# Token and gates carried in the scattered rows of a two-layer attention and expert kernel

**Profiler page.** One profiled execution on the slowest core, in us unless ns is written; L12 is line 12 of the kernel. 1 busy time (PEld: TensorE's weight loads), 2 busy tenths in 40 slices (PEclk: granted clock), 3 DMA queues, 4 the chain that ended last, 5 costly groups with the idle time before them and its releaser, 6 DMA issues.

```text
span 623.3 us, 7982 instructions
## 1 busy us (share of the span) xinstructions
PE 555.0 (89%) x2867; PEld 363.5 (58%) x2867; DVE 250.0 (40%) x701; ACT 208.1 (33%) x392; POOL 104.3 (17%) x142
## 2 busy tenths in 40 slices
PE   2999998988899997987989999992499999999995
PEld 1446555545788885753444445551367666676663
DVE  5466784642446443746456442510122121222111
ACT  1445533433447443354343623200011221212211
POOL 2302300223010202000000000277202111111111
PEclk9999998989899997589798989997699999999999
DMA  8300019942012312940000061031292211222111
GB/s 308 120 1 1 1 44 352 374 70 67 18 60 85 94 35 66 372 170 2 0 1 2 0 232 47 18 109 26 77 296 35 35 25 26 34 35 35 26 12 28
DMA packets 42894, 52.01 MB, mean 83 GB/s; under 512 B 9501, under 2 KB 36573, under 8 KB 42848
## 3 DMA queue, kind: packets, MB, share of 16 engines
q1 hardware_dynamic: 30320, 37.91, 18.9%
q0 software_dynamic: 4848, 6.73, 5.7%
q10 hardware_dynamic: 7680, 6.78, 3.5%
HBM read 39.04 MB, written 12.37 MB: 82 GB/s over the span
## 4 chain that ended last, share of the span: by engine, by line
PE 79%; DVE 7%; issue 5%; ACT 5%; POOL 2%; DMA 1%; ACTq 0%; DVEq 0%; POOLq 0%; another core or an unknown queue 0%
PE PS L1646 15%; PE PS L713 8%; PE PS L1671 8%; PE PS L724 7%; PE PS L741 6%; PE PS L1570 5%; PE PS L1447 4%; PE PS L1458 4%; PE PS L318 4%; PE PS L1581 4%; PE PS L298 4%; PE PS L1659 2%; PE PS L287 2%; DVE W L873 1%; PE PS L731 1%
## 5 line engine op out<-in xcount | busy, mean ns | idle before, releaser
L873 DVE TENSOR_REDUCE W<-PS 128x2 f32<-128x512 f32 x128 | 84.8, 687 | 68.3 <-PE PS L713 67.4
L713 PE MATMUL PS<-W 32*128 32x256 f32 x512 | 96.7, 429 | 6.8 <-ACT W L575 5.3
L1646 PE MATMUL PS<-W,PR 128*128 x304 | 99.2, 470 | 0.0
L724 PE MATMUL PS<-W 32*128 32x512 f32 x256 | 93.8, 665 | 2.0 <-ACT W L965 1.3
L713 PEld LDWEIGHTS PS<-W 32*128 32x128 f32 x512 | 63.8, 200 | 39.3 <-issue 18.7
L1646 PEld LDWEIGHTS PS<-W,PR 128*128 128x128 f32 x304 | 55.6, 192 | 31.2 <-issue 7.3
L1416 POOL DMA_INDIRECT scratch_x<-W,posi x24 | 23.3, 970 | 207.3 <-DVE posi L1384 156.3
L1671 PE MATMUL PS<-W,PR 128*128 x228 | 56.1, 388 | 0.7 <-DVE PR L1692 0.7
L2360 POOL DMA_INDIRECT out<-PR,slots x19 | 29.6, 1557 | 150.1 <-ACT PR L2306 145.8
L1671 PEld LDWEIGHTS PS<-W,PR 128*128 128x128 f32 x228 | 41.6, 189 | 15.0 <-issue 7.3
L1581 PE MATMUL PS<-W,PR 128*128 128x256 f32 (+1 forms) x96 | 26.4, 423 | 20.2 <-issue 16.8
(11 more groups left out here) (245 smaller groups left out, 682.4 us busy)
## 6 DMA issues: line engine op xcount, KB each, us to landing
W<-in_L_ffn_W SPq DMA_DIRECT2D x16, 512.0 KB, 9.1
W<-in_rguT SPq DMA_DIRECT2D x5, 1408.0 KB, 10.5
W<-in_rdT SPq DMA_DIRECT2D x5, 640.0 KB, 11.6
W<-in_mask SPq DMA_DIRECT2D x3, 1024.0 KB, 13.7
scratch_x<-W SPq DMA_DIRECT2D x1, 2816.0 KB, 18.0
W<-in_rguT ACTq DMA_DIRECT2D x2, 1408.0 KB, 10.7
VR<-scratch_x SPq DMA_DIRECT2D x19, 128.0 KB
PR<-scratch_x SPq DMA_DIRECT2D x16, 128.0 KB, 2.2
```

Of the source, the lines that this page charges most:

```text
L713: m = pe.matmul(PS[:, u % 3, q * FK:(q + 1) * FK], QT[r:r + 32, g, c:c + 128], KT[r:r + 32, g, b * FK:(b + 1) * FK], start=True, stop=True)
L724: pe.matmul(PS[:, 3 + u % 3, :], KT[r:r + 32, g, b * FK + kb * 128:b * FK + (kb + 1) * 128], QT[r:r + 32, g, 512 * b:512 * (b + 1)], start ...
L873: dve.tensor_reduce(NM[:, s % 2, q:q + 2, c], PS[:, u % 3, :].rearrange("p (q n) -> p q n", q=2), AX, ALU.max).then_inc(sem("m_free"), 1)
L1646: m = pe.matmul(PS[:, b0 + hf, 0:352], XS[:, r % 2, k, :], W[:, bass.ds(slot * SLOT + o, 352)], start=(k == 0), stop=(k == 1))
```

**Timings so far.**

| what | value |
|---|---|
| time, median of 3 runs (lowest, highest) | 624.0 us (622.48, 626.88) |
| the profiled execution, its time | 624.5 us |
| the profiled execution, its span | 623.3 us |
| TensorE busy | 555.0 us (89%) |
| VectorE, ScalarE, GpSimd busy | 250.0, 208.1, 104.3 us |
| chain that ended last: TensorE, VectorE, issue, ScalarE, GpSimd | 79%, 7%, 5%, 5%, 2% |
| 405 to 415 us: TensorE busy, granted clock | 9.80 of 10 us, 1.00 |
| 424 to 441 us: TensorE busy, granted clock | 0.47 of 17 us, 0.60 |
| 441 to 452 us: TensorE busy, granted clock | 7.54 of 11 us, 0.66 |
| 470 to 623 us: TensorE busy, granted clock | 146.53 of 153 us, 1.00 |

**Task.**

```python
x = x + attention0(layernorm(x), ctx)
x = x + ffn0(layernorm(x))            # 8 experts, one per token, times its gate
x = x + attention1(layernorm(x), ctx)
h = layernorm(x)
probs = softmax(h @ wr.T + rb)
scores, idx = top_k(probs, 2)
scores = scores / scores.sum(-1, keepdims=True)
w = sum(scores[..., None] * one_hot(idx, 7), -2)
out = silu(h @ sg.T) * (h @ su.T) @ sd.T           # shared expert, width 704
for e in range(7):
    out = out + w[..., e:e+1] * (silu(h @ rg[e].T) * (h @ ru[e].T)) @ rd[e].T
return x + out
```

**Change tried.** A row of layer 1 is 260 values wide instead of 256. The four more hold the token's number, the gate of its second expert, the difference of its two gates, and the number of its first expert. The table in DRAM, its 16 scatters and its read are gone; VectorE takes token and gate of each tile out of the loaded rows (`take_slots`), and the next load into that buffer waits for it. The layer-1 list has a DRAM array of its own, with its own padding write of 22 tiles. In layer 0, GpSimd computes only the factors of batch 0's rows, and VectorE and ScalarE normalise two row tiles each.

```diff
@@ places in DRAM and the padding
-    ws = nc.dram_tensor("scratch_whose", [TILES1 * 128, 2], F32).ap()
+    xs1 = nc.dram_tensor("scratch_rows", [TILES1 * 128, ROW1], F32).ap()
...
-        sp.dma_start(ws.rearrange("(t p) c -> p t c", p=128), nobody[:, :].unsqueeze(1).to_broadcast([128, TILES1, 2])
-                     ).then_inc(sem("wz"), 16)
+        sp.dma_start(xs1.rearrange("(t p) c -> p t c", p=128),
+                     RB[1][:, 0, 0:ROW1].unsqueeze(1).to_broadcast([128, TILES1, ROW1])).then_inc(sem("wz"), 16)
...
-        experts_sp(TILES1)
+        experts_sp(TILES0)
@@ pool_norm: GpSimd computes only the factors of the rows
-        for i, (dst, src) in enumerate(pairs):
-            pool.tensor_scalar(dst, src, MV[:, c0 + i, 0:1], NW[:, 2, c0 + i:c0 + i + 1], ALU.subtract, ALU.mult
-                               ).then_inc(sem(mark), 1)
+        settle_pool(p, pool.tensor_tensor(t, MV[:, c0:c0 + n, 0], y, ALU.mult))
+        pool.tensor_scalar(NW[:, 4, c0:c0 + n], t, -1.0, None, ALU.mult).then_inc(sem(mark), 1)
@@ act_step
             if l == 0 and s == 4 and i == 6:
-                act_xt("close0", (6, 7), 0)
+                act_xt("close0", (6,), 0)
+            if l == 0 and s == 6 and i == 3:
+                act.wait_ge(sem("deviations"), 1)
+                for j in (2, 3):
+                    normal_act("rows0_0", j, OB[:, 0, j, :], X[:, j, :]).then_inc(sem("rows"), 1)
@@ fast_dve
+        def rows_early():
+            for _ in range(4):
+                yield
+            dve.wait_ge(sem("deviations"), 1)
+            for j in (0, 1):
+                normal_dve("rows0_0", j, OB[:, 0, j, :], X[:, j, :]).then_inc(sem("rows"), 1)
+                yield
...
-            late = aggregates(v, COLUMN["rows0_0"], rows_of(0)) if s == 5 else empty
+            late = aggregates(v, COLUMN["rows0_0"], rows_of(0)) if s == 5 else rows_early() if s == 6 else empty
             dve_step(0, s, v, late)
+            if s == 4:
+                dve_xt("close0", 0)
+            whole(late)
@@ choose_experts, gates1: the first expert and the gates into the rows
+        for b in range(NB):
+            dve.tensor_copy(OB1[b][:, :, R_FIRST], rs[:, 2, 4 * b:4 * b + 4]).then_inc(*v.up())
...
-        dve.tensor_copy(whose[:, 0, :, 1], gw[:, 0, :]).then_inc(sem("gates1"), 1)
-        dve.tensor_tensor(whose[:, 1, :, 1], gw[:, 0, :], rs[:, 4, :], ALU.mult).then_inc(sem("gates1"), 1)
+        settle(v, dve.tensor_tensor(gw[:, 1, :], gw[:, 0, :], rs[:, 4, :], ALU.mult))
+        for b in range(NB):
+            ts = slice(4 * b, 4 * b + 4)
+            dve.tensor_copy(OB1[b][:, :, R_GATE], gw[:, 1, ts]).then_inc(sem("gates1"), 1)
+            dve.tensor_tensor(OB1[b][:, :, R_MORE], gw[:, 0, ts], gw[:, 1, ts], ALU.subtract).then_inc(sem("gates1"), 1)
@@ beside1 of second_dve
             elif n == 5:
+                gates1(v)
                 dve.wait_ge(*full(7, "ranks1"))
                 whole(places1(v, full_free(7, "ranks1")))
                 whole(tables1(v))
-                gates1(v)
@@ scatter
+        elif l:
+            pool.wait_ge(sem("wz"), 16)
+            pool.wait_ge(sem("gates1"), 4)
+            pool.wait_ge(sem("tokens"), 2)
...
-    def scatter_rows(c, t):
+    def scatter_rows(l, c, t):
         off = bass.IndirectOffsetOnAxis(ap=posi[:, c, t:t + 1].bitcast(U32), axis=0)
-        return pool.indirect_dma_start(xs, off, OB[:, t // 4, t % 4, :], None)
+        return pool.indirect_dma_start(xs1 if l else xs, off, (OB1[t // 4] if l else OB[:, t // 4, :, :])[:, t % 4, :], None)
@@ tiles1
-                if r == 0:
-                    act.wait_ge(sem("slots"), 16)
+                act.wait_ge(sem("slots"), 2 * (r + 1))
...
-                if r == 1:
-                    act.wait_ge(sem("whose"), 32 * NT)
-                    act.dma_start(slots[:, :, :], ws.rearrange("(t p) c -> p t c", p=128)).then_inc(sem("slots"), 16)
...
+            def take_slots(r):
+
+                row, mine = XL[:, r % 2, :], slots[:, r, 1:2]
+                settle(v, dve.tensor_scalar(mine, row[:, R_FIRST:R_FIRST + 1], tef[:, r:r + 1], None, ALU.is_equal))
+                dve.scalar_tensor_tensor(mine, mine, row[:, R_MORE:R_MORE + 1], row[:, R_GATE:R_GATE + 1], ALU.mult, ALU.add
+                                         ).then_inc(sem("slots"), 1)
+                dve.tensor_copy(slots[:, r, 0:1].bitcast(I32), row[:, R_TOKEN:R_TOKEN + 1].bitcast(I32)).then_inc(sem("slots"), 1)
...
                 dve_mul(r)
+                if r + 1 < n:
+                    take_slots(r + 1)
...
-            pool.wait_ge(sem("wz"), 16)
-            pool.wait_ge(sem("gates1"), 2)
-            for c in range(2):
-                for t in range(NT):
-                    off = bass.IndirectOffsetOnAxis(ap=posi[:, c, t:t + 1].bitcast(U32), axis=0)
-                    pool.indirect_dma_start(ws, off, whose[:, c, t, :], None).then_inc(sem("whose"), 16)
             pool.wait_ge(sem("begun"), 48)
-            pool.wait_ge(sem("slots"), 16)
...
                 if r > 1:
-                    sp.wait_ge(sem("x1_turned"), r - 1)
-                sp.dma_start(XL[:, r % 2, :], xs[r * 128:(r + 1) * 128, :]).then_inc(sem(f"xl1_{r % 2}"), 16)
+                    sp.wait_ge(sem("slots"), 2 * (r - 1))
+                sp.dma_start(XL[:, r % 2, :], xs1[r * 128:(r + 1) * 128, :]).then_inc(sem(f"xl1_{r % 2}"), 16)
```

More of the change, by code:

```diff
@@ L33 @@
 SLOT = 2 * 2 * F1 + NJ1 * D
+ROW1 = D + 4
+R_TOKEN, R_GATE, R_MORE, R_FIRST = D, D + 1, D + 2, D + 3
 EXP0 = 2 * F0 + NJ0 * D
@@ L38 @@
 MAGIC = float(0x5F3759DF)
-CONSTS = 14
+CONSTS = 11
 class Steps:
@@ L83, in build @@
     HB = VR[:, 0:2 * F1].rearrange("p (a n) -> p a n", a=2)
-    XL = VR[:, 2 * F1:2 * F1 + 2 * D].rearrange("p (a n) -> p a n", a=2)
+    XL = VR[:, 2 * F1:2 * F1 + 2 * ROW1].rearrange("p (a n) -> p a n", a=2)
     PR = sb("PR", [128, 4096], F32)
@@ L157, in build @@
     nt8 = sb("nt8", [128, 8, 8], F32)
-    te = CT[:, 1024:1024 + TILES1 * 8].rearrange("p (t e) -> p t e", e=8)
+    te = CT[:, 4 * ROW1:4 * ROW1 + TILES1 * 8].rearrange("p (t e) -> p t e", e=8)
+    OB1 = [CT[:, 0:4 * ROW1].rearrange("p (t c) -> p t c", c=ROW1),
+           WP[:, :, :, :].rearrange("p i k n -> p (i k n)")[:, 0:4 * ROW1].rearrange("p (t c) -> p t c", c=ROW1)]
     tef = sb("tef", [128, TILES1], F32)
@@ L165, in build @@
     gw = sb("gw", [128, 2, NT], F32)
-    whose = sb("whose", [128, 2, NT, 2], F32)
-    nobody = sb("nobody", [128, 2], F32)
     slots = sb("slots", [128, TILES1, 2], F32)
@@ L367, in statistics, with pool_norm @@
         dve.wait_ge(sem(NORM_SEM[fast]), NORMS[fast][name])
-    def pool_norm(p, name, pairs, mark):
-        c0, n = COLUMN[name], len(pairs)
+    def pool_norm(p, name, n, mark):
+        c0 = COLUMN[name]
         a, b, y, t = (NW[:, i, c0:c0 + n] for i in range(4))
@@ L505, in pool_start @@
                       allow_small_or_imprecise_dtypes=True).then_inc(c, 1)
-        pool.iota(whose[:, :, :, 0].bitcast(I32), pattern=[[0, 2], [128, NT]], base=0, channel_multiplier=1).then_inc(c, 1)
-        pool.iota(nobody[:, 0:1].bitcast(I32), pattern=[[0, 1]], base=NB * S, channel_multiplier=1).then_inc(c, 1)
-        pool.memset(nobody[:, 1:2], 0.0).then_inc(c, 1)
         pool.memset(one8[:, :], 1.0).then_inc(c, 1)
@@ L524, in pool_start @@
         pool.memset(RB[1], 0.0).then_inc(sem("pads"), 1)
+        pool.wait_ge(sem("pads"), 1)
+        pool.iota(RB[1][:, 0, R_TOKEN:R_TOKEN + 1].bitcast(I32), pattern=[[0, 1]], base=NB * S, channel_multiplier=1
+                  ).then_inc(sem("pads"), 1)
     def act_start():
@@ L750, in pe_turn_out, with turn_batch @@
         filled(7, m)
-    def turn_batch(use, b):
+    def turn_batch(use, rows):
         claim_both(use)
         for k in range(2):
-            filled(6 + k, turn4(6 + k, [OB[:, b, j, :] for j in range(4)], k))
+            filled(6 + k, turn4(6 + k, rows, k))
     def project_batch(use, before, wi, b):
@@ L766, in project_batch, with rows_for @@
                 filled(6 + j // 2, m)
+    def rows_for(l, b):
+        return [OB[:, b, i, :] if l == 0 else OB1[b][:, i, 0:D] for i in range(4)]
     def turn_rows(l, b):
@@ L771, in turn_rows @@
         for k in range(2):
-            turn4(k, [OB[:, b, j, :] for j in range(4)], k).then_inc(sem(f"rows_turned_{l}"), 1)
+            turn4(k, rows_for(l, b), k).then_inc(sem(f"rows_turned_{l}"), 1)
     def pe_beside(l, s, i):
@@ L789, in pe_beside @@
             elif (s, i) == (4, 5):
-                turn_batch("close0", 0)
+                turn_batch("close0", rows_for(0, 0))
             elif (s, i) == (6, 5):
                 pe.wait_ge(*at(0, "rows", 4))
-                turn_batch("rows0_0", 0)
+                turn_batch("rows0_0", rows_for(0, 0))
             elif (s, i) == (7, 1):
@@ L804, in pe_beside @@
                 pe.wait_ge(sem("x1_rows"), 8)
-                turn_batch("x1_1", 1)
+                turn_batch("x1_1", rows_for(0, 1))
             elif (s, i) == (1, 7):
```

(53 more changed lines are left out.)

**Effect.** Change in run time: -4.0%.

The changed kernel takes 599.29 us (median of 10 runs, 595.82 to 603.99) against 623.77 us (621.22 to 627.62) for the kernel before, run beside it. The ratio is 0.9603, with a 95% interval of 0.9567 to 0.9639: 24.5 us faster. Some executions run at a lower granted clock and take a little longer; the ratios leave them out and so differ slightly from the quotient of two medians. The profiled execution of the kernel after has a span of 595.7 us, 27.6 us less than the 623.3 us of before.

The account below looks back on a forecast made before the run. It took TensorE's stall between layer 1's shared and routed experts as the target, and the expert tiles as bound by TensorE. Sum: 624 - 16 (routed stretch) - 2 (layer 0) + 1 (rows, padding) = 607 us, range 598 to 618.

Parts of the forecast that it names:

- The stall is tied to the table scatters: Layer 1, between shared and routed experts: TensorE's 16.83 us without work was read as tied to GpSimd's sixteen table scatters.
- 16 us from the routed stretch, 20 at best: Layer 1: routed matmuls start near 432 us instead of 452 us, 20 us at best; 16 us counted.
- Some of the delay may stay: Before layer 1's routed matmuls: some code or DMA delay may remain, so 16 us counted instead of 20 us.
- Gates ahead of the scatters, about 1 us: Layer 1: gates move ahead of the row scatters, about 1 us; those scatters then end near 422 us.
- 1 to 2 us from layer 0: Layer 0: TensorE waited 2.10 us for GpSimd's normalised rows; ScalarE and VectorE sharing them gains 1 to 2 us.
- 1 us for the longer rows and the padding: Cost of layer 1's longer rows and 2.9 MB of new padding: perhaps 1 us.
- The way to a slower kernel, a load within 4 us of its use: Expert tiles: landing takes 6 us, not under 4; 17 tiles wait 2 us each, 34 us, about 641 us.

**Why the prediction came out, and what it mis-sized.**

The main cause of the measured gain is that GpSimd no longer issues sixteen more indirect DMAs right behind the sixteen row scatters, beside the last chunks of the shared expert. With these sixteen put back, writing zeros to a table that nobody reads, the changed kernel took 626.4 us, 0.9989 of the time before; without them it took 599.3 us, 0.9603. From the start of the last chunk's up products to the first routed matmul the traces show 29.3 us before, 7.1 us after, and 30.4 us with the scatters put back. While such a run of DMAs lasts, ScalarE and VectorE get word of TensorE's finished matmuls late. Each chunk goes from TensorE to ScalarE, VectorE and back, so TensorE then stops as well: it was busy for 0.47 of 17 us between 424 and 441 us before, and for all 17 us after.

**The stall is tied to the table scatters: right.** The prediction said so from ScalarE's and VectorE's starts at 430.69 and 440.56 us beside scatters that went on to 441.2 us. The experiments narrow it. One scatter behind each of sixteen tiles cost nothing (598.6 us). Sixteen with an eighth of the rows cost all of it (624.9 us), sixteen with 1040-byte rows too (623.5 us). GpSimd busy for 16.8 us in the same place with memsets cost nothing (600.0 us).

**16 us from the routed stretch, 20 at best: too small.** This is the mis-sized term. Between the shared expert's chunk 6 and the first routed matmul the trace gained 22.2 us (26.10 less 3.92). The prediction took 4 us off its best case for delay that might stay, and those 4 us were not lost. The other 2.2 us lie behind the row scatters. The prediction allowed 6 us from their end to the landing of tile 0 and 4 us more to the routed matmuls (422, 428 and 432 us). The trace has 5.3 us from their end to the turn of tile 0 (418.3 to 423.56 us) and 2.3 us to the routed matmuls at 425.86 us. The end of the scatters itself was forecast well: 418.3 us in place of 422 us, with the program 3.9 us ahead at chunk 6. The clock is part of the 22.2 us: the granted clock was 0.66 from 441 to 452 us before, and the last two down products took 3.50 and 3.77 us that take 1.99 us each now, 3.3 us in those alone.

**The slow clock behind the gap: left out.** A further 1.5 us were gained from the first routed matmul to the end (27.6 less 26.10), and the sum has no term for them. The first eight routed matmuls took 3.90 us before, at a granted clock of 0.67 from 452 to 456 us, and take 2.56 us now: 1.3 of the 1.5 us.

**Some of the delay may stay: right, but it cost 1.2 us and not 4.** One silu of the kernel after starts at 419.47 us, on matmuls that were over by about 415.3 us, near the end of the sixteen row scatters that remain. It came 4 us late, but TensorE had other matmuls queued and stood for 1.18 us.

**Gates ahead of the scatters, about 1 us: right.** VectorE's gate steps run from 394.51 to 395.43 us, 0.9 us. The row scatters still begin 2.8 us earlier than before (398.27 against 401.06 us), since the down product of chunk 5 came 4.3 us earlier (395.19 against 399.49 us).

**1 to 2 us from layer 0: too small.** The wait of TensorE fell from 2.10 to 1.08 us, as forecast in kind. With this part alone on the kernel before, the time was 620.8 us, ratio 0.9917 (0.9896 to 0.9937), so 3.9 to 6.5 us. What makes up the rest beyond the 1.0 us of wait is open. The changed kernels with sixteen scatters put back hold this part too, and yet were not faster than the kernel before (623.5 to 626.4 us), so its gain is not seen in every kernel that has it. The dips of the granted clock fall elsewhere in every trace (0.83 from 130 to 140 us with this part alone, 1.00 in the full change, 0.83 before), and one profiled execution of each kernel can't attribute them.

**1 us for the longer rows and the padding: not seen.** The row scatters take 0.96 us each as before, and the whole changed kernel is faster than the sum. No run took this part alone, so a small cost is not ruled out.

**The way to a slower kernel, a load within 4 us of its use: did not come, and the 4 us were misread.** The load of a tile now waits until VectorE has copied the slots, behind the multiplication. The prediction held such a load against the next transposition, 4 us later. But the load that the copy releases fills the buffer for the tile after that one. In the kernel after, the copy at 437.84 us releases the load of tile 4; tile 3 is turned next, at 442.62 us, and tile 4 only at 451.21 us, 13.2 us after its load starts (timeline, 436 to 440 us, and the chain, which runs through TensorE alone there):

```profile
437.84 0.15 DVE L2375 COPY slots<-VR 128x1 int32<-128x1 int32 x1
438.02 0.32 SPq L2405 DMA_DIRECT2D VR<-scratch_rows  x1
```

```profile
442.62 0.22 PE PS L2314 x2
...
451.21 0.22 PE PS L2314 x2
...
459.81 0.22 PE PS L2314 x2
```

The median from issue to landing is 2.1 us for these loads. One of them, issued while the weights came in (424 to 427 us), took 7.0 us, more than the 6 us that the prediction feared, and no tile waited for it. The tiles keep the period of 8.59 us that they had before (451.21 less 442.62, against 495.68 less 487.09). So a landing of 6 us would not have cost the 34 us of that forecast either.

The sum was 607 us, a gain of 17 us; the medians differ by 24.5 us, and 599.3 us lies near the lower end of the range of 598 to 618 us. The trace's gains add up to 27.6 us because the profiled execution of the kernel after (596.9 us) is faster than its median of 599.3 us. The trace's 27.6 us are 10.6 us more than the sum's 17: 1.9 us up to chunk 6 (3.9 in place of 2), 6.2 us from there to the routed matmuls, 1.5 us behind, and 1 us is the cost that did not appear. The first of these is the least sure. In five traces of kernels that run alike up to the last up products of the shared expert, those start anywhere from 418.67 to 425.39 us, against 422.59 us before. The stretch behind that point is 7.1 to 7.7 us long in each of the three without sixteen more scatters there.

One other reading of the stall can be set aside. The page "Runtime: NRT & Kernel Launch" of the Trainium skill (Instruction fetch mechanics) says that an engine's instruction memory is refilled in blocks by DMA, so a late refill could stop an engine. The kernel before shows no such packet in the whole stretch; this is the DMA view of 392 to 453 us, where the queues that moved anything are listed and none is of the kind "instruction":

```profile
q0 software_dynamic: 1280, 2.12, 10.4%
q10 hardware_dynamic: 704, 1.52, 8.1%
q1 hardware_dynamic: 432, 0.39, 4.7%
```

Yet ScalarE and VectorE started again at 430.69 and 440.56 us, inside it. With the sixteen scatters put back, with 128 or with 16 rows each, the profile has one such packet in the gap, between 429 and 431 us, and ScalarE started again only 15 to 19 us later (448.00 and 446.49 us). So no refill that the profile records ended those waits. What inside the chip holds TensorE's word back while GpSimd issues indirect DMAs one behind the other is not settled: whether the matmuls themselves finish late or only their semaphores are late, no row shows. No run had a number of extra scatters between none and sixteen back to back, so it is open how many it takes, and none had fewer DMA packets to a scatter. Nor was a long run of indirect DMAs tried in the middle of the expert tiles, where GpSimd's output scatters would have had to wait for it.

**What to carry to other kernels.**

Count the indirect DMAs that GpSimd issues back to back while other engines pass small pieces to each other, and not their bytes. Here sixteen of them, right behind sixteen others, cost 24 to 27 us of the kernel (623.5 to 626.4 us against 599.3) with 8-byte rows, 1040-byte rows or an eighth of the rows alike, 23 us of it in the one stretch, and nothing one to a tile. Let rows carry their own metadata, or spread such DMAs over a stage in which GpSimd pauses. When a wait's releaser reads "remote", compare the waiter's start with the recorded end of the work it needs: a gap of many microseconds there is a late answer, which a look at busy shares doesn't show. Where a gap of TensorE goes away, count the slow clock behind it as well. And before a buffer's load is called tight, count which tile it is for: with two buffers it need not be the next one. Where two whole kernels are compared, compare the length of the stretch too, since the part ahead of it moved by up to 6.7 us between traces here.

**What the runs showed of the hardware that was not expected.**

- ScalarE started up to 22.8 us after the recorded end of the matmuls that it waited for (425.19 to 448.00 us), with the DMA engines almost idle in most of that time.
- While the scatters go on, VectorE's word reaches TensorE at once: with 16 rows a scatter, TensorE starts 0.05 us after the multiplication that ends at 429.70 us, with full 8-byte scatters 0.05 us after the one that ends at 429.13 us (TensorE at 429.18).
- The release comes a few microseconds after the last indirect DMA of the run has been issued: 5.0 us (441.2 to 446.21) before the change, 4.8 us (443.2 to 448.00) with the table put back, 6.7 us (439.8 to 446.49) with an eighth of the rows.
- The delay builds up. In the kernel after, with sixteen row scatters from 398.27 us on, the silu at 410.27 us comes on time (its matmuls were over by about 410.2 us) and the next, at 419.47 us, 4 us late.
- Scattering 16 rows in place of 128 shortens an indirect DMA on GpSimd only from 0.96 to 0.84 us.
